# Graph attention: ReLU ramps in SBUF four units deep, transposed probabilities in two pairs of PSUM banks, copies of two units at a time

### What does this kernel compute?

```python
def gat_layer(x, adj, W, a_self, a_neigh, b):
    feat = jnp.einsum('nf,hfo->hno', x, W)
    attn_self = jnp.einsum('hno,ho->hn', feat, a_self)
    attn_neigh = jnp.einsum('hno,ho->hn', feat, a_neigh)
    e = attn_self[:, :, None] + attn_neigh[:, None, :]
    e = jax.nn.leaky_relu(e, 0.2)
    e = e + MASK_VAL * (1.0 - adj)[None, :, :]
    alpha = jax.nn.softmax(e, axis=-1)
    out = jnp.einsum('hnm,hmo->hno', alpha, feat) + b[:, None, :]
    out = jnp.transpose(out, (1, 0, 2)).reshape(out.shape[1], -1)
    return jax.nn.elu(out)

def per_graph(x, a):
    h = gat_layer(x, a, W0, a_self0, a_neigh0, b0)
    return gat_layer(h, a, W1, a_self1, a_neigh1, b1)
...
x = x + vmap(per_graph)(ctx_512, _layernorm(x))
```

### Which lines change?

The ramps move from two PSUM banks to one SBUF tile of four units, so that `relu` runs up to four units ahead of the masked sum, whose second input is now in SBUF. The four PSUM banks of ramps and transposes become two pairs for transposes: TensorE fills a pair with two units, and VectorE copies both in one instruction of 128x1024 elements, behind every second masked sum. TensorE waits for whole pairs, and `pt_ready` counts pairs.

```diff
@@ -86,7 +86,7 @@
     PAIRS = H // 2
     ALL_PAIRS = PHASES * PAIRS
     OUT_PAIRS = B * PAIRS
-    H_BANKS, PT_BANKS = 2, 2
+    RAMPS, PT_PAIRS = 4, 2
     PROBS, COPY_LAG = 8, 6
     STEPS = 3 * PAIR
     SUMS = {2: range(0, 2), 3: range(2, 3), 4: range(3, 4)}
@@ -140,6 +140,7 @@
         s_high = [sb(f"g_s8{i}", [P, NT, H]) for i in range(SLOTS)]
         t_all = [sb(f"g_tb{i}", [P, H, N]) for i in range(SLOTS)]
         near = sb("g_near", [P, LAG, N])
+        ramp = sb("g_h", [P, RAMPS, N])
         eneg = sb("g_e", [P, LAG, N])
         emin = sb("g_emin", [P, LAG])
         prob = sb("g_p", [P, PROBS, N])
@@ -151,8 +152,7 @@
         res = sb("g_res", [P, N])
         xo = [sb(f"g_xo{i}", [P, NT, P]) for i in range(RING)]
 
-        h_bank = [stack.enter_context(nc.psum_tensor(f"g_h{i}", [P, N], FP32)) for i in range(H_BANKS)]
-        pt_bank = [stack.enter_context(nc.psum_tensor(f"g_pt{i}", [P, NT, P], FP32)) for i in range(PT_BANKS)]
+        pt_bank = [stack.enter_context(nc.psum_tensor(f"g_pt{i}", [P, 2, NT, P], FP32)) for i in range(PT_PAIRS)]
         o_bank = stack.enter_context(nc.psum_tensor("g_o", [P, N], FP32))
         r_bank = stack.enter_context(nc.psum_tensor("g_r", [P, NT, P], FP32))
         prep_bank = [stack.enter_context(nc.psum_tensor(f"g_f{i}", [P, D], FP32)) for i in range(2)]
@@ -367,11 +367,11 @@
                             last.then_inc(feat_ps, 1)
 
                 def transposes(n):
-                    if n >= PT_BANKS:
-                        pe.wait_ge(pt_ready, n - PT_BANKS + 1)
+                    if n // 2 >= PT_PAIRS:
+                        pe.wait_ge(pt_ready, n // 2 - PT_PAIRS + 1)
                     pe.wait_ge(p_ready, n + 1)
                     for c in range(NT):
-                        last = nc.tensor.transpose(pt_bank[n % PT_BANKS][:, c, :], prob[:, n % PROBS, c * P:(c + 1) * P], ident[:, :])
+                        last = nc.tensor.transpose(pt_bank[n // 2 % PT_PAIRS][:, n % 2, c, :], prob[:, n % PROBS, c * P:(c + 1) * P], ident[:, :])
                     last.then_inc(pt_ps, 1)
 
                 def finish(pr, step):
@@ -392,7 +392,7 @@
                                                     start=True, stop=True)
                         last.then_inc(r_ps, 1)
                     if step == 2:
-                        pe.wait_ge(pt_ready, PAIR * (pr + 1))
+                        pe.wait_ge(pt_ready, PAIR // 2 * (pr + 1))
                         if pair == 0:
                             pe.wait_ge(feat_ready, (k + 1) * NT)
                         if pr:
@@ -454,10 +454,10 @@
                     for part in range(2):
                         if local == T_PARTS[part][0] * NT:
                             act.wait_ge(t_in[part], 16 * (k + 1))
-                    if n >= H_BANKS:
-
-                        act.wait_ge(e_ready, n - H_BANKS + 1)
-                    nc.scalar.activation(h_bank[n % H_BANKS][:, :], t_all[k % SLOTS][:, h, :], ACT.Relu, scale=4.0,
+                    if n >= RAMPS:
+
+                        act.wait_ge(e_ready, n - RAMPS + 1)
+                    nc.scalar.activation(ramp[:, n % RAMPS, :], t_all[k % SLOTS][:, h, :], ACT.Relu, scale=4.0,
                                          bias=s_high[k % SLOTS][:, t, h:h + 1]).then_inc(high_ready, 1)
 
                 for n in range(PREP_FIRST, PREP_FEAT + 10):
@@ -465,7 +465,7 @@
                 root(0)
                 for n in range(PREP_FEAT + 10, PREP_END):
                     prepare(0, n)
-                for n in range(H_BANKS):
+                for n in range(RAMPS):
                     relu(n)
                 for n in range(ALL_UNITS + 2 * PAIR):
                     if n < ALL_UNITS:
@@ -474,8 +474,8 @@
                             act.wait_ge(pt_ps, n - PROBS + 1)
                         nc.scalar.activation(prob[:, n % PROBS, :], eneg[:, n % LAG, :], ACT.Exp, scale=-1.0, bias=emin[:, n % LAG:n % LAG + 1],
                                              accum_out=rsum[:, n // PAIR % RING, n % PAIR:n % PAIR + 1]).then_inc(p_ready, 1)
-                    if n + H_BANKS < ALL_UNITS:
-                        relu(n + H_BANKS)
+                    if n + RAMPS < ALL_UNITS:
+                        relu(n + RAMPS)
                     for m in range(1, B):
                         if n == mask_phase(m) * UNITS + 18:
                             root(m)
@@ -542,16 +542,17 @@
                     dve.wait_ge(near_ready, n + 1)
                     if n >= LAG:
                         dve.wait_ge(p_ready, n - LAG + 1)
-                    V.tensor_tensor_reduce(out=eneg[:, n % LAG, :], in0=near[:, n % LAG, :], in1=h_bank[n % H_BANKS][:, :],
+                    V.tensor_tensor_reduce(out=eneg[:, n % LAG, :], in0=near[:, n % LAG, :], in1=ramp[:, n % RAMPS, :],
                                            scale=-1.0, scalar=3.0e38, op0=ALU.add, op1=ALU.min,
                                            accum_out=emin[:, n % LAG:n % LAG + 1]).then_inc(e_ready, 1)
 
-                def copy_probT(n):
-                    dve.wait_ge(pt_ps, n + 1)
+                def copy_probT(q):
+                    n = 2 * q
+                    dve.wait_ge(pt_ps, n + 2)
                     if n >= RING * PAIR:
                         dve.wait_ge(pv_done, n // PAIR - RING + 1)
                     hh, t = divmod(n % PAIR, NT)
-                    V.tensor_copy(probT[:, n // PAIR % RING, hh, :, t * P:(t + 1) * P], pt_bank[n % PT_BANKS][:, :, :]).then_inc(pt_ready, 1)
+                    V.tensor_copy(probT[:, n // PAIR % RING, hh, :, t * P:(t + 2) * P].rearrange("p c (a s) -> p a c s", a=2), pt_bank[q % PT_PAIRS][:, :, :, :]).then_inc(pt_ready, 1)
 
                 def finish(pr, step):
 
@@ -599,8 +600,8 @@
                 for n in range(ALL_UNITS + STEPS):
                     if n < ALL_UNITS:
                         masked(n)
-                    if COPY_LAG <= n < ALL_UNITS + COPY_LAG:
-                        copy_probT(n - COPY_LAG)
+                    if COPY_LAG <= n < ALL_UNITS + COPY_LAG and n % 2:
+                        copy_probT((n - COPY_LAG) // 2)
                     for pr in pairs_at(n):
                         finish(pr, n - PAIR * (pr + 1))
                     for k in preparing_at(n):
```

### Where does the old version spend its time?

How to read it: one execution, slowest core, us unless ns; L and a number is a source line. 1 busy time by engine, 2 the same in 40 slices (tenths; PEclk the granted TensorE clock), 3 DMA queues, 4 the chain that set the end, 5 groups by cost and what they waited for, 6 DMA issues and landing times. The chain is left out here.

```text
span 2176.1 us, 35931 instructions
## 1 busy us (share of the span) xinstructions
PE 1826.1 (84%) x10447; PEld 1030.9 (47%) x10447; DVE 1444.2 (66%) x3063; ACT 1055.0 (48%) x1893; POOL 881.3 (41%) x949
## 2 busy tenths in 40 slices
PE   4689877998539999999982399999999429999997
PEld 2244443444325555555542123333333428888885
DVE  5887877788575666566654488888885674545453
ACT  5588877788322333333323256666667422323232
POOL 5466686677104554555542211111111014444442
PEclk8899988999759999999995599999999759999999
DMA  4110221111446889888556922111111627998894
GB/s 146 54 40 40 88 59 49 40 50 40 166 127 148 182 200 233 211 207 202 114 89 186 172 53 55 54 54 54 54 54 32 239 75 200 231 235 228 237 232 68
DMA packets 202126, 271.77 MB, mean 125 GB/s; under 512 B 83484, under 2 KB 121852, under 8 KB 200956
## 3 DMA queue, kind: packets, MB, share of 16 engines
q1 hardware_dynamic: 156315, 166.52, 24.8%
q0 software_dynamic: 38544, 97.02, 21.6%
q10 hardware_dynamic: 7121, 6.44, 1.4%
HBM read 200.25 MB, written 69.17 MB: 124 GB/s over the span
## 5 line engine op out<-in xcount | busy, mean ns | idle before, releaser
L2067 DVE TENSOR_REDUCE a_negmax<-a_m 128x1 f32<-128x512 f32 x512 | 340.4, 689 | 92.3 <-PE a_m L1917 89.2
L291 POOL TENSOR_TENSOR g_near<-g_mask,g_tb 128x512 f32<-128x512 f32 x256 | 322.4, 1280 | 102.6 <-DVE g_emin L545 101.7
L2016 ACT ACTIVATE a_prob<-a_s 128x1024 f32<-128x1024 f32 x256 | 260.5, 1021 | 122.4 <-PE a_s L1928 119.9
L1464 PE MATMUL f_gu_bank<-f_wgu,f_xT 128*128 x768 | 266.8, 490 | 2.5 <-ACT f_xT L1512 2.5
L1258 PEld LDWEIGHTS s_gu_bank<-s_xT,s_wgu 128*128 128x128 f32 x2048 | 240.5, 193 | 31.8 <-issue 27.7
L374 PE MATMUL g_pt<-g_ident,g_p 128*128 128x128 f32 x1024 | 172.3, 298 | 93.0 <-DVE g_pT L554 87.4
L1258 PE MATMUL s_gu_bank<-s_xT,s_wgu 128*128 128x128 f32 x2048 | 241.0, 276 | 1.6 <-ACT s_xT L1288 1.6
L1426 POOL DMA_INDIRECT out<-f_y,f_ids x96 | 151.0, 1573 | 211.1 <-DMA out<-f_y,f_ids 164.8
L1917 PE MATMUL a_m<-a_kT,a_qT 112*128 (+1 forms) x512 | 204.4, 401 | 36.0 <-DMA a_kT<-a_one_rows 24.9
L475 ACT ACTIVATE g_p<-g_e,g_emin 128x512 f32<-128x512 f32 x256 | 183.5, 717 | 98.7 <-DVE g_emin L545 98.0
L374 PEld LDWEIGHTS g_pt<-g_ident,g_p 128*128 128x128 f32 x1024 | 121.7, 149 | 222.6 <-DVE g_pT L554 153.6
(11 more groups left out here) (291 smaller groups left out, 2754.2 us busy)
## 6 DMA issues: line engine op xcount, KB each, us to landing
s_wgu<-in_L_ffn_w_gate_up SPq DMA_DIRECT2D x32, 1024.0 KB
f_wgu<-in_L_ffn_gate_up_proj SPq DMA_DIRECT2D x32, 768.0 KB
s_wd<-in_L_ffn_w_down SPq DMA_DIRECT2D x32, 512.0 KB
a_qT<-q_parts SPq DMA_DIRECT2D x217, 64.0 KB, 2.2
g_tb<-neighbours SPq DMA_DIRECT2D x8, 1536.0 KB, 7.8
f_wd<-in_L_ffn_down_proj SPq DMA_DIRECT2D x32, 384.0 KB
q_parts<-p_part SPq DMA_DIRECT2D x48, 128.0 KB, 2.3
g_tb<-neighbours SPq DMA_DIRECT2D x8, 512.0 KB, 4.4
```

The costliest lines, as they stand in the source:

```text
L291: pool.tensor_tensor(near[:, n % LAG, :], mask[slot][:, local % NT, :], t_all[k % SLOTS][:, local // NT, :], ALU.add).then_inc(near_ready, 1)
L1464: last = nc.tensor.matmul(gu_bank[j % TR][:, 0:F], xT[j % TR][:, c, :], wgu_flat[:, bass.ds(place_of[j] + c * F, F)], start=(c == 0), stop ...
L2016: nc.scalar.activation(prob[n][:, :, :], s_bank[n % RING][:, :, :], ACT.Exp).then_inc(p_ready, 1)
L2067: V.tensor_reduce(negmax[k % RING][:, st, head:head + 1], m_bank[n % RING][:, :], X_AXIS, ALU.max, negate=True).then_inc(m_read, 1)
```

### How long did it take before?

| | |
|---|---|
| time, median of 3 | 2181.58 us (2178.99 to 2362.51) |
| profiled execution: time, span | 2177.86 us, 2176.1 us |
| mean granted TensorE clock | 0.914 of full speed |
| busy over the whole span | PE 1826.1 us (84%), DVE 1444.2 (66%), ACT 1055.0 (48%), POOL 881.3 (41%) |
| graph attention, 256 units | from about 27 to 545 us of the span |

### What was expected?

The prediction took GpSimd's add and VectorE's masked sum, one after the other, to bound a unit at 1.95 us; 58 us lost less some 12 us for copies and rings made it 46 us slower, 2228 us, range 2172 to 2295 us.

### Faster or slower?

Change in run time: +1.5%.

| | before | after |
|---|---|---|
| time, median | 2180.28 us | 2210.5 us (2210.36 to 2216.17) |
| ratio to before | | 1.0152, 95% interval 1.0126 to 1.0179 |
| span of the profiled execution | 2176.1 us | 2208.6 us |
| mean granted TensorE clock | 0.914 | 0.906 |
| start of the last masked sum | 540.8 us | 569.7 us |

What follows compares the result with a forecast made beforehand.

Steps and rivals of the forecast that it cites:

- both terms of its sum: Graph attention: 58 us lost as quick stretches rise, less some 12 us for copies and rings, 46 us slower.
- add and masked sum would run one after the other: Graph attention: VectorE's masked sum, reading two SBUF inputs, can't run during GpSimd's add, so a unit takes at least both.
- a product of two SBUF tiles: VectorE in the trace before: 0.72 us with GpSimd idle, 1.47 us begun inside an add, ending 0.55 us after it.
- the floor of a unit: Graph attention: add plus masked sum, 1.28 + 0.67 = 1.95 us per unit, 62 us for 32 units.
- the price: Quick stretches of the graph attention, about half the units, rise from some 1.5 to 1.95 us: 128 x 0.45 = 58 us.
- the gain: Graph attention: copies and rings give back some 12 us of the 58 us lost.
- VectorE's time for copies: Graph attention: 128 of 256 copies go, at most 0.19 us saved per pair, 0.1 in earnest: 10 to 25 us.
- The larger chance: Whole kernel: slower by over 2%, chance 0.51.
- the class that was given 0.41: Whole kernel: time within 2% of before, chance 0.41.
- The prediction's way to the other side: Graph attention: adds run while VectorE copies pairs or waits for TensorE, exclusion hidden: about 2150 us; over 2% faster 0.08.
- a third of 95 us of VectorE's idle time: Graph attention, way to the other side: deeper rings take a third of VectorE's idle time, some 95 us in the stage.

### Why the forecast held: right side and range, both terms of its sum too small

**The main cause.** VectorE's masked sum, which took one input from PSUM before, now reads two tiles from SBUF, and it can't run while GpSimd's add reads SBUF: its mean went from 0.68 to 1.06 us over all 256 units, 97 us more. The evidence that it is this and not the new place of the ramps by itself: with GpSimd's add replaced by fills that only write SBUF, the same masked sum took 0.68 us again and the stage's last unit started at 498.8 us instead of 569.7. The same replacement in the kernel before moved it by 6.2 us only, from 540.8 to 534.6. So the exclusion costs some 65 us of this stage (70.9 - 6.2). The deeper banks and joined copies, with the ramps, give 36 us back (534.6 to 498.8 between the two kernels with fills), and 65 - 36 is the 29 us by which the stage grew. The whole kernel went from 2180.28 to 2210.5 us.

**Step by step.** The prediction said that add and masked sum would run one after the other; it read this off a product of two SBUF tiles that had taken 1.47 us instead of 0.72 beside an add. That held: a masked sum begun inside an add ended 0.56 us after it. The Trainium skill, page "SBUF — State Buffer", section "Who interferes with whom", says that a VectorE instruction with two SBUF inputs contends with a GpSimd instruction that reads SBUF and not with one that only writes it. The runs agree on both halves: a mean of 1.06 us with adds, 0.68 us with fills. One reading was off without harm: the product of 0.72 us did not run with GpSimd idle. An add ran from 89.98 to 91.25 us, and the product began at 91.07 and ended at 91.79, 0.54 us behind that add; beside fills these products took 0.68 us.

It then put the floor of a unit at 1.28 + 0.67 = 1.95 us. The floor is 1.85 us: instructions in a row start 1.24 us (adds) and 0.61 us (masked sums) apart, less than their recorded durations. The 32 stretches of 8 units into which the stage divides show it: 14 of them took 14.8 or 14.9 us, 8 times 1.85, whether they had taken 12.8 us before or 16.1. Only three were shorter, the first of phases 0 and 1 (14.4 and 13.7 us) and the last of all.

It took the price as 58 us, half of the units rising by 0.45 us from some 1.5. The price was some 65 us, near in size though made up otherwise. In the kernel before, 15 of the 32 stretches took less than 14.8 us, and these took some 13 us for 8 units, over 1.6 us per unit; they rose by 30 us together, about what the stage lost. The rest of the price is what the change would have gained: with fills, 22 stretches took less than 14.8 us, at 1.55 us per unit on average. Four waits of over 4 us each are in it too, where GpSimd ran several adds in a row.

The term that failed most is the gain, put at 12 us. Without the exclusion it is 36 us: the ramps in SBUF give 4 (534.6 to 530.8 us), the pairs of banks with the joined copy 32 (530.8 to 498.8). In that sum the deeper rings of banks had no price of their own; what it worked out was VectorE's time for copies, 10 to 25 us. The joined copy itself saves little of that time: 1.14 us from its start to the next instruction's, against twice 0.60, some 9 us over 128 pairs. Of the 32 us VectorE's busy time gives 12, and 20 are idle time that it no longer has. With it the waits of TensorE's weight loads for copies fell from 132.8 to 76.1 us between these two kernels, which fits TensorE running further ahead. Beside adds, too, four stretches in which TensorE had been behind went from 15.7 or 16.1 us before the change to 14.8 us for 8 units. With adds, the kernel with the ramps in SBUF alone took 2233.5 us and the one with four single banks besides, without the joined copy, 2216.9, so 17 of the 23 us down to the whole change's 2210.5 were already there (12 of 19 by the start of the last masked sum); for the kernels with fills the two parts were not told apart. Under the exclusion the pairs are worth less, 19 us (588.6 to 569.7 us), as hardly a stretch gets below 14.8 us.

So 46 us was forecast and 30 measured. The larger chance, 0.51, had gone to over 2% slower, and 1.5% lies in the class that was given 0.41. The errors of the two terms, 7 us in the price and 24 in the gain, partly cancel, and the range of 2172 to 2295 us was wide enough to take in no change at all: that the time fell into it says less than the masked sum's duration does.

The prediction's way to the other side, in which the adds run while VectorE copies or waits, so that the exclusion stays hidden, did not come: 109 of 256 masked sums waited for adds. Its gain, a third of 95 us of VectorE's idle time, was sized better than the 12 us, as 36 us came without the exclusion. The exclusion was hidden only in part: from fills to adds VectorE's busy time in the whole change rose by 98 us (399.0 to 496.9) and its idle time fell by 27 (69.4 to 42.1), which makes the 71 us by which the stage grew.

Open: why what follows the graph attention took 7 to 18 us longer in the profiled executions with fills than in the same kernels with adds; and whether TensorE's granted clock, 0.92 in this stage before, 0.88 after and 0.93 in the whole change with fills, has a share in the loss outside the 14 stretches that adds and masked sums fill.

### What carries over to other kernels?

Before an operand of VectorE moves from PSUM to SBUF, count how many of the instruction's inputs would then be in SBUF, and look what GpSimd does meanwhile: here freeing two PSUM banks that way cost 53 us by itself. Banks given to the slower ring, with joined copies, can pay for it in part (23 us here), so the two are priced apart, each by a run of its own. An engine that goes from 53 to 64 us busy in 65 while its work has not grown is waiting inside its instructions: compare the minimum, median and maximum duration of the group, not its busy share.

### What did the runs show of the hardware?

- A waiting masked sum mostly gets its turn after the add that is running: of the 109 that waited in the whole change, 105 took at most 1.76 us. The other four took 4.5 to 4.9 us, while up to three adds ran in a row, 3.73 us. In each of these four a GpSimd instruction that issues a load (0.77 us) stood directly ahead of adds in a row; the masked sum at 235.77 us began inside one, 0.23 us before the three adds. Beside other such issues masked sums got their turn; why these four did not is open.
- GpSimd waits too: its add rose from a mean of 1.28 to 1.45 us in the whole change, where two masked sums run in a row; where they take strict turns, in the kernel with the ramps in SBUF and single copies, it stayed at 1.28 us.
- Joining two copies from PSUM, 128x512 to 128x1024, saves only 0.07 us: 1.14 us against twice 0.60, from start to start.
